# A maximum of their own for each batch's attention keys, with a common factor applied later

### Which function is being tuned?

```
x (2, 512, 128), cond_8 (2, 8)
c = sum of the top two of eight gelu MLPs per batch, by softmax(cond_8), + a shared gelu MLP      # 128 -> 512 -> 128
q, k, v = c @ Wq, c @ Wk, c @ Wv                    # 16 heads of 64
dash = (data * 64**-0.25) @ proj.T;  diag = sum(data**2) / 16
qf = (exp(dash_q - diag_q - max over features) + 1e-6) / 8
kf = (exp(dash_k - diag_k - max over everything, both batches) + 1e-6) / 8
kv = kf^T v;  num = qf kv;  den = qf . sum_n kf;  attn = num / den @ Wo
out1 = layernorm(c + attn);  enc = layernorm(out1 + elu(out1 @ W1 + b1) @ W2 + b2)
x = x + enc
x = x + top-2-of-8 gelu MLPs (x @ masked weights mixed by cond_8) + bias      # only the first 512 tokens' MLP input
```

### What was edited?

Each batch gets its own maximum (`kmx1`, `nkmx` with two columns). `k_exp 0-3` need only batch 0's. When the common maximum is known (`k_all`), ScalarE makes one factor per batch (`k_scale`), which multiplies the batch's G (for batch 0 by VectorE, `g_scale`) and its key sum. Batch 0's keys are projected into three banks (6, 7 and 4) while the others still serve the MLPs; the MLP output product of batch 1 ends after them. The key weights are loaded ahead of the last MLP's, some buffers move (`gl` to `prod`, G of batch 0 to banks 6 and 7), and all four lists are new.

```diff
     "tensor": """
...
-        c_in 22-23, c_out 19-20, fold_m 2, k_proj 0-1, c_out 21-23, k_proj 2-5, fold_m 3, k_proj 6-7, q_proj 0, k_max 0,
-        q_proj 1, k_max 1, q_proj 2, y_tok 1, q_proj 3-4, ks 0, g 0, q_tr 0, kvo 0, q_tr 1, attn 0-1, q_tr 2, q_proj 5,
-        q_tr 3, attn 2-3, ks 1, g 1, ln_norm 0, w1 0-3, q_proj 6, w2 0-3, q_proj 7, ln_norm 1, q_tr 4, c2 0, f_in 0,
...
+        c_out 16-18, c_in 20-23, k_proj 0-3, c_out 19-22, k_max 0, c_out 23, k_max 1, y_tok 0-1, k_proj 4-6, g 0,
+        fold_m 2-3, k_proj 7, q_proj 0, k_max 2, q_proj 1, k_max 3, q_proj 2-3, ks 0, kvo 0, q_proj 4, q_tr 0, attn 0,
+        q_tr 1, attn 1, q_tr 2, q_proj 5, q_tr 3, attn 2-3, ks 1, q_proj 6, g 1, ln_norm 0, w1 0-3, w2 0-3, q_proj 7,
+        ln_norm 1, q_tr 4, c2 0, f_in 0-1, kvo 1, f_in 2-3, q_tr 5, f_in 4-5, f_out 0-2, f_in 6-7, attn 4, f_in 8,
...
     "vector": """
...
-        c2_acc 2, c_in 11-16, c2_acc 3-4, c_in 17-19, fold_m 0, c2_acc 5-6, fold_m 1, y_tok 0, c_in 20-23, moe_coef 0,
-        k_proj 0-4, fold_m 2, k_proj 5, fold_m 3, k_proj 6-7, k_max 0-1, q_proj 0, k_max 2, q_proj 1, y_tok 1, c2_acc 7,
-        q_proj 2-3, ks 0, q_den 0-2, attn_sum 0, q_den 3, attn_sum 1, q_proj 4, attn_sum 2-3, ks 1, ln_stat 0, q_den 4,
-        ln_norm 0, ln_out 0, q_proj 5, w1 0-3, elu 0-3, q_proj 6, enc_sum 0, ln_stat 1, ln_norm 1, w_split 14, ln_out 1,
...
+        x_bias 0, c_in 17-19, c2_acc 4-6, c_in 20-21, fold_m 0, c2_acc 7, fold_m 1, k_proj 0-3, k_max 0, c_in 22-23,
+        k_max 1-2, y_tok 0, k_proj 4, y_tok 1, k_proj 5, moe_coef 0, k_proj 6, fold_m 2-3, k_proj 7, k_max 3, q_proj 0,
+        k_max 4, q_proj 1, k_max 5, q_proj 2, k_all 0, q_proj 3, g_scale 0, ks 0, q_den 0-1, attn_sum 0, q_den 2,
+        attn_sum 1, q_den 3, q_proj 4, attn_sum 2-3, ks 1, ln_stat 0, q_proj 5, ln_norm 0, q_proj 6, ln_out 0, q_den 4,
+        w1 0-2, elu 0-1, w1 3, elu 2-3, w_split 14, enc_sum 0, ln_stat 1, ln_norm 1, ln_out 1, c2 0, w_split 15,
...
     "gpsimd": """
-        w_split 1-3, c2_mask 0, w_split 4-11, y 0, k_proj 0-1, w_split 12-13, y 1, k_proj 2-7, q_proj 0-1, k_sum 0,
...
+        w_split 1-4, c2_mask 0, w_split 5-11, y 0, k_proj 0-3, y 1, w_split 12-13, k_proj 4-5, k_sum 0, k_proj 6-7,
+        q_proj 0-3, q_exp 0-3, k_sum 1, q_proj 4, ln_stat 0, q_proj 5, q_exp 4, ln_tok 0, ln_stat 1, q_exp 5,
...
+        def proj_bank(h, dd):
+
+            return bank[EARLY[(2 * h + dd) % 3]] if h < NH // 2 else bank[2 * (h % 2) + dd]
+
+        def proj_before(h, dd):
+
+            if h >= NH // 2:
+                if h < NH // 2 + 2:
+                    return (s_h, NI)
+                return (s_sq, h - 1) if not dd else (s_kdd, h - 1) if h - 2 < NH else (s_qc, h - 1 - NH)
+            job = 2 * h + dd - 3
+            if job < 0:
+                return ((s_m, 1), (s_m, 2), (s_yh, 1))[job + 3]
+            return (s_kdd, job // 2 + 1) if job % 2 else (s_sq, job // 2 + 1)
 
...
+            load_mlp(2)
+            load_mlp(3)
+            load_proj("wk")
+            load_mlp(4)
+            load_proj("wq")
...
                 elif name == "k_exp":
                     act.wait_ge(s_karg, i + 1)
-                    act.wait_ge(s_nkmx, 1)
-                    fn(kf[:, i, :], kf[:, i, :], ACT.Exp, bias=nkmx[:, :]).then_inc(s_kf, 1)
+                    b = i // TPB
+                    act.wait_ge(s_nkmx, b + 1)
+                    fn(kf[:, i, :], kf[:, i, :], ACT.Exp, bias=nkmx[:, b:b + 1]).then_inc(s_kf, 1)
+                elif name == "k_scale":
+
+                    act.wait_ge(s_nkall, 1)
+                    fn(kscale[:, :], nkmx[:, :], ACT.Exp, scale=-1.0, bias=nkall[:, :]).then_inc(s_ksc, 1)
                 elif name == "q_exp":
                     act.wait_ge(s_qarg, 2 * (i + 1))
                     fn(qf[:, i % 4, :], qf[:, i % 4, :], ACT.Exp).then_inc(s_qexp, 1)
                 elif name == "g":
                     for u in range(2):
                         act.wait_ge(s_G, 2 * i + u + 1)
-                        if i and u == 0:
+                        if i == 0:
+                            fn(G[:, u * HALF:(u + 1) * HALF], gbank[i][u][:, :], ACT.Copy).then_inc(s_Graw, 1)
+                            continue
+                        if u == 0:
+                            act.wait_ge(s_ksc, 1)
                             act.wait_ge(s_kvo, 2 * i)
-                        if u == 0:
                             act.wait_ge(s_epsy, i + 1)
-                        fn(G[:, u * HALF:(u + 1) * HALF], bank[4 + u][:, :], ACT.Identity, bias=epsy[:, i:i + 1]).then_inc(s_Gev, 1)
+                        fn(G[:, u * HALF:(u + 1) * HALF], gbank[i][u][:, :], ACT.Identity, scale=kscale[:, i:i + 1],
+                           bias=epsy[:, i:i + 1]).then_inc(s_Gev, 1)
...
                 elif name == "fold_m":
 
                     kind, u = folded[i]
-                    if i < 2:
-                        pe.wait_ge(s_voev, H // 4 - 1 + i)
-                    else:
-                        pe.wait_ge(*((s_yk, 1) if i == 2 else (s_m, i - 1)))
+                    pe.wait_ge(*((s_voev, H // 4 - 1 + i) if i < 2 else (s_Graw, i - 1)))
                     for a in range(4):
                         ins = mm(fbank[i % 2][:, a * P:(a + 1) * P], (wkT if kind == "mk" else wqT)[:, 4 * u + a, :], projbd[:, :],
                                  start=True, stop=True)
@@ -747,8 +782,8 @@
                     if i == 0:
                         pe.wait_ge(s_const, 2)
                     pe.wait_ge(s_yh, i + 1)
-                    pe.wait_ge(s_m, len(folded) if i else 1)
-                    tiles(fbank[i], lambda j: yT[:, i * S + j * P:i * S + (j + 1) * P]).then_inc(s_ytr, 1)
+                    pe.wait_ge(*((s_yk, 1) if i else (s_nkmx, 1)))
+                    tiles(bank[4], lambda j: yT[:, i * S + j * P:i * S + (j + 1) * P]).then_inc(s_ytr, 1)
                 elif name in ("k_proj", "q_proj"):
                     q = name == "q_proj"
                     if i % TPB == 0:
@@ -758,39 +793,40 @@
                         if i == 0:
                             pe.wait_ge(*ready(("wq" if q else "wk", u)))
                             pe.wait_ge(*ready(("mq" if q else "mk", u)))
-                        if h < 2:
-                            pe.wait_ge(s_h, NI)
-                        else:
-                            pe.wait_ge(s_sq, h - 1)
-                            pe.wait_ge(*((s_kdd, h - 1) if h - 2 < NH else (s_qc, h - 1 - NH)))
...
+                        pe.wait_ge(*proj_before(h, 0))
+                        mm3(proj_bank(h, 0)[:, :], y, lambda k: block(("wq" if q else "wk", u), k), True, True).then_inc(s_pj, 1)
+                        pe.wait_ge(*proj_before(h, 1))
+                        mm3(proj_bank(h, 1)[:, :], y, lambda k: block(("mq" if q else "mk", u), k), True, True).then_inc(s_dd, 1)
                 elif name == "k_max":
 
-                    if i == 0:
-                        pe.wait_ge(s_kmx1, 1)
-                        pe.wait_ge(s_m, len(folded))
-                        pe.wait_ge(s_yk, 1)
-                        nc.tensor.transpose(bank[6][0:1, 0:P], kmx1[:, 0:1], ident[:, :]).then_inc(s_kmt, 1)
+                    b, back = divmod(i, 2)
+                    if back == 0:
+                        pe.wait_ge(s_kmx1, b + 1)
+                        if b == 0:
+                            pe.wait_ge(s_const, 2)
+                        pe.wait_ge(*((s_yk, B) if b else (s_sq, NH // 2)))
+                        nc.tensor.transpose(bank[4][0:1, 0:P], kmx1[:, b:b + 1], ident[:, :]).then_inc(s_kmt, 1)
                     else:
-                        pe.wait_ge(s_kmx, 1)
-                        mm(bank[6][:, P:P + 1], minus[0:1, :], kmx[0:1, 0:1], start=True, stop=True).then_inc(s_kmb, 1)
+                        pe.wait_ge(s_kmx, b + 1)
+                        mm(bank[4][:, P:P + 1], minus[0:1, :], kmx[0:1, b:b + 1], start=True, stop=True).then_inc(s_kmb, 1)
                 elif name == "g":
 
                     pe.wait_ge(s_kf, (i + 1) * TPB)
-                    pe.wait_ge(s_yk, B)
+                    pe.wait_ge(s_yk, i + 1)
                     if i:
                         pe.wait_ge(s_ksev, 2 * i + 2)
+                    else:
+                        pe.wait_ge(s_sq, NH // 2)
                     for u in range(2):
                         for j in range(TPB):
                             n = i * TPB + j
-                            ins = mm(bank[4 + u][:, :], yk[:, n, :], kf[:, n, u * HALF:(u + 1) * HALF], start=(j == 0), stop=(j == TPB - 1))
+                            ins = mm(gbank[i][u][:, :], yk[:, n, :], kf[:, n, u * HALF:(u + 1) * HALF], start=(j == 0), stop=(j == TPB - 1))
                         ins.then_inc(s_G, 1)
                 elif name == "ks":
 
                     pe.wait_ge(s_kfs, (i + 1) * (TPB - 1))
-                    pe.wait_ge(*((s_qT, 2 * TPB) if i else (s_yk, B)))
+                    pe.wait_ge(*((s_qT, 2 * TPB) if i else (s_m, len(folded))))
```

(109 more changed lines are left out.)

32 lines of the change are left out of this document (4 added, 28 removed).

### What does the profiler show before the change?

The page is one execution under the profiler, slowest core; times in us unless marked ns, Lnnn a source line. Parts: engine busy times, 40 slices in busy tenths (PEclk is TensorE's granted clock), DMA queues, the critical chain, the costliest instruction groups (busy, mean ns, idle before and its releaser), DMA issues.

```text
span 247.4 us, 3133 instructions
## 1 busy us (share of the span) xinstructions
PE 227.0 (92%) x1011; PEld 157.6 (64%) x1011; DVE 164.2 (66%) x310; ACT 126.4 (51%) x206; POOL 99.0 (40%) x74
## 2 busy tenths in 40 slices
PE   3899999999999999789689898967999999999993
PEld 0467676668686888564379644943777667555851
DVE  2563362326595997999999998977947244826735
ACT  3523163228434446990398244758197235257630
POOL 2220541205428756898877767135512002400010
PEclk9999999999999999999999999995699999999999
DMA  5499945210010000000350016500001020100002
GB/s 154 146 200 219 340 160 170 85 42 5 0 45 0 0 3 0 0 0 0 127 216 5 0 32 203 180 0 3 0 0 42 3 85 0 42 3 1 0 0 85
DMA packets 16672, 16.06 MB, mean 65 GB/s; under 512 B 1272, under 2 KB 13048, under 8 KB 16528
## 3 DMA queue, kind: packets, MB, share of 16 engines
q1 hardware_dynamic: 16656, 15.86, 22.1%
HBM read 15.32 MB, written 0.54 MB: 64 GB/s over the span
## 4 chain that ended last, share of the span: by engine, by line
PE 78%; DVE 16%; issue 2%; DMA 1%; POOL 1%; SPq 0%; POOLq 0%
PE bank L686 13%; PE bank L687 12%; PE bank L688 12%; PE bank L869 11%; PE bank L723 8%; PE bank L823 6%; PE bank L692 4%; PE bank L788 3%; DVE qdiag L981 2%; DVE qmx L979 2%; DVE qmd L983 2%; PE bank L733 2%; PE bank L844 1%; PE bank L804 1%; PE bank L743 1%
## 5 line engine op out<-in xcount | busy, mean ns | idle before, releaser
L686 PE MATMUL bank<-xy,wring 128*128 128x512 f32 x78 | 39.8, 510 | 2.6 <-issue 1.7
L581 ACT ACTIVATE qf<-bank 128x512 f32<-128x512 f32 x40 | 24.0, 603 | 30.2 <-PE bank L688 29.6
L526 POOL TENSOR_TENSOR wring<-fbuf,wring 128x512 fp32r<-128x512 f32 x13 | 16.7, 1299 | 46.1 <-ACT wring L581 46.1
L581 ACT ACTIVATE hs<-bank 128x512 f32<-128x512 f32 x32 | 18.9, 598 | 30.9 <-PE bank L688 23.8
L687 PE MATMUL bank<-xy,wring 128*128 128x512 f32 x78 | 31.7, 406 | 0.0
L688 PE MATMUL bank<-xy,wring 128*128 128x512 f32 x78 | 31.5, 404 | 0.0
L869 PE MATMUL bank<-hs,dring 128*128 128x512 f32 x64 | 30.2, 592 | 0.0
L686 PE MATMUL bank<-wring,xy 128*128 128x512 f32 x64 | 26.5, 414 | 2.6 <-ACT qf L581 2.6
L581 ACT ACTIVATE sq<-bank 128x512 f32<-128x512 f32 x32 | 19.2, 601 | 15.0 <-PE bank L688 14.7
L559 POOL TENSOR_TENSOR prod<-qf,ksB 128x1024 f32<-128x1024 f32 x8 | 19.8, 2486 | 15.3 <-ACT qf L581 15.0
L920 DVE SCALAR_TENSOR_TENSOR hs<-bank,rt_w,qf 128x512 f32<-128x512 f32 x16 | 11.9, 749 | 20.8 <-PE bank L688 15.5
(11 more groups left out here) (129 smaller groups left out, 434.3 us busy)
## 6 DMA issues: line engine op xcount, KB each, us to landing
dring<-in_moe_w SPq DMA_DIRECT2D x8, 256.0 KB, 2.6
kf<-ce_scratch SPq DMA_DIRECT2D x1, 2048.0 KB, 8.9
kf<-in_moe_w SPq DMA_DIRECT2D x8, 256.0 KB, 4.7
fbuf<-in_skill_gate SPq DMA_DIRECT2D x4, 256.0 KB, 7.4
fbuf<-in_skill_up SPq DMA_DIRECT2D x4, 256.0 KB, 7.1
dring<-in_skill_down SPq DMA_DIRECT2D x4, 256.0 KB, 5.5
xT<-in_xT SPq DMA_DIRECT2D x2, 256.0 KB, 3.4
kf<-in_wvT SPq DMA_DIRECT2D x1, 512.0 KB, 5.6
```

What stands on the lines that cost most here:

```text
L526: g.tensor_tensor(block(key, 1), arrival(i)[0], block(key, 0).bitcast(F32), ALU.subtract).then_inc(s_w, 1)
L581: return nc.scalar.activation(out, in_, f, **k)
L686: mm(out, lhs(1), rhs(0), start=start, stop=False)
```

### How long did it take before?

| What | Before |
|---|---|
| median of 3 runs | 247.2 us (246.89 to 249.8) |
| the profiled execution: time, span | 249.15 us, 247.4 us |
| TensorE matmul busy | 227.0 us (92%), mean granted clock 0.979 |
| VectorE, ScalarE, GpSimd busy | 164.2, 126.4, 99.0 us |
| chain that ended last, by engine | TensorE 78%, VectorE 16% |
| one ScalarE copy of 128x512 (into qf) | 0.603 us |
| one GpSimd subtract of 128x512 (into wring) | 1.299 us |

### What was expected?

The prediction took VectorE to bound the kernel from the key projections on. Some 6.5 us leaving less 6 us coming gave a gain of half a microsecond to one; forecast 246.0 us, 239.5 to 252.5 us with 8 chances in 10.

### Did it help?

New time over old: 1.0265, so slower.

The changed kernel takes 255.12 us (4 runs, 254.45 to 255.23) against 248.44 us (246.89 to 249.80): the ratio is 1.0265, with a 95% interval of 1.0184 to 1.0346. It is slower, by about 6.7 us; whether by more than 2%, the interval leaves open.

What follows compares the result with a forecast made beforehand.

Steps and rivals of the forecast that it cites:

- The sum: Forecast's balance: some 6.5 us leave VectorE's crowded stretch, 6 us come, so a gain of half a microsecond to one.
- From the key projections on, VectorE sets the pace: Key projections onward: VectorE, busy 9.83 of 10 us between 110 and 120 us, holds up queries, attention and later work.
- What leaves the crowded stretch is worth 6.5 us: VectorE's crowded stretch: c2b accumulation moved, query operations shortened, keys begun about 1.5 us earlier; together some 6.5 us.
- The last accumulation into c2b: VectorE's crowded stretch: this operation moves out to the MLPs, taking 2.5 us with it.
- The eight query operations on 128x8: Queries: operations taking 1.47 us beside GpSimd's key sums take 0.17 us elsewhere; 2.5 us counted for several.
- the wait of 2.66 us: Keys: taken as VectorE's wait for batch 1's keys, 2.66 us, to be replaced and not removed.
- The chain from the last MLP products to batch 1's keys lies bare for about 2 us: Between both batches' keys: only two small transposes cover ScalarE's copies and GpSimd's subtraction; about 2 us of TensorE and VectorE bare.
- G ahead of the last key tile starves VectorE for about 2 us: Last key tile: batch 0's G, 7 us of TensorE, stands ahead of it; VectorE lacks work for about 2 us.
- Two scalings of G at 0.7 us each: Added work: two scalings of G, estimated at 0.7 us each like other evictions.
- The way to slower that had been named: Bare chain grows, clock falls behind it, costing 4 us more atop unhidden G: about 253 us; slower by over 2% had 0.23.

### Why was the prediction wrong?

The forecast was 246.0 us, no change to speak of; the kernel became slower, 255.12 us against 248.44, a ratio of 1.0265 (1.0184 to 1.0346). The sum itself, 6.5 us less 6, gives half a microsecond; the forecast took 1.2 us off the 247.2 us known then, which is little beside the miss.

**The main cause** is the new order of the lists, in two places that cost about alike, and behind it VectorE's scaling of G; the second maximum itself showed no net cost in the end. With the last MLP products, the routing coefficients and G put back around the keys, the ratio fell to 1.0124 (1.0051 to 1.0198). With only the lists behind batch 0's attention put back it fell to 1.0132 (1.0048 to 1.0217). With both it was 1.0107 (1.0022 to 1.0193), 249.88 us: the two don't add up. With both put back, and G of batch 0 scaled by ScalarE as it is evicted instead of by VectorE, the two maxima ran at 246.10 us, a ratio of 0.9858 (0.9774 to 0.9941).

These runs came from several chips and were granted different clocks. At about the same clock the loss goes down to nothing in two steps: the changed kernel took 254.45 to 255.23 us (clock 0.979 to 0.983) where the kernel before took 249.15 to 250.10 (0.979); with both parts of the lists back it was 248.99 and 249.74 us against 246.16 to 246.85 (0.993); with ScalarE's scaling as well 247.06 and 247.10 us (0.992 and 0.991) against 247.04 to 247.66 (0.991). The split between the parts isn't exact: taking out the early G with VectorE's scaling alone, under the changed lists, brought nothing that can be told (1.0241, 1.0171 to 1.0311).

**"From the key projections on, VectorE sets the pace": the step that failed first.** By the chain that the profile follows back from the end, TensorE set the pace through the keys in the kernel before, and VectorE only from 103.4 us on. The stretch on which the step rested, 110 to 120 us, lies in VectorE's part and says nothing of the keys. In the changed kernel TensorE, with one eviction of ScalarE at the end, kept the pace 8.8 us longer, until 112.2 us; 6.9 of these are G, and 1.2 are TensorE's own idle time between the keys of the two batches. What VectorE had from there to the queries' first normalisation became 4.2 us shorter (11.2 against 15.5 us), as the sum had meant it to, and yet that normalisation began 4.5 us later. The experts began at 177.88 us instead of 170.85.

**"What leaves the crowded stretch is worth 6.5 us": right in its pieces, even a little small.** The last accumulation into c2b took 0.34 us instead of 2.52. The eight query operations on 128x8 took 1.4 us together instead of 4.4, where 2.5 us had been counted. The keys began 2.6 us earlier (67.53 against 70.14 us), where 1.5 had been counted. But the wait of 2.66 us was not one for batch 1's keys: it stood in batch 0's, ahead of the third token tile.

**"The chain from the last MLP products to batch 1's keys lies bare for about 2 us": right, in size too.** VectorE waited 4.79 us there, 2.1 more than the 2.66 us that the sum took as replaced; TensorE waited 0.34 and 0.88 us. Batch 1's first key half came 2.1 us later than before although batch 0's came 2.6 us earlier. Covering the chain again, with the routing coefficients back ahead of the keys, in a kernel that already had G late, took the time from 254.31 to 251.47 us on the same chip.

**"G ahead of the last key tile starves VectorE for about 2 us": priced on the wrong engine.** VectorE's waits there came to 4.0 us (3.57, 0.27 and 0.16). But the cost is TensorE's: its 6.9 us of G set the pace there, where in the kernel before they had run beside VectorE's work, and the last key half came 10 us later. With G moved back alone the last key half and the first normalisation came 4.4 and 4.5 us sooner, yet the time fell only from 255.12 to 254.31 us (ratio 1.0223). An early station gained is not time gained: G then stood between the queries and the attention, VectorE waited 1.74 us for the attention's product, and the layer norm's output was only 2.1 us sooner.

**Left out of the sum: the routing coefficients.** They moved from ahead of the keys to behind key tile 5, and took 1.26 and 2.27 us there instead of 1.26 and 0.68. In the changed kernel they are not on the chain that the profile follows back, as VectorE waited for G behind them; with G moved back alone they are (91.39 to 94.81 us).

**"Two scalings of G at 0.7 us each": the size isn't fixed.** They took 1.73 us together in the changed kernel, 1.00 us with G moved back, and 3.03 us in the profiled run with both parts of the lists back, where TensorE waited 1.85 us for them.

**The other step that failed: the sum stopped at the keys and queries.** It put the new order behind the attention at nothing. There the layer norm's four operations took 4.04 us instead of 1.11, while GpSimd worked on queries and products, and 2.8 us of work on query tile 6 stood ahead of the layer norm's output: it fell from 2.9 us behind to 7.7 us behind within one stretch. Undoing this order alone returned nothing (255.18 us, ratio 1.0246), because the experts' lists had been arranged for it: TensorE then waited 2.64 us for a query tile. Undoing it together with those lists gave 250.97 us (ratio 1.0132). In that run's profile the experts began 1.1 us sooner than in the changed kernel and lasted 1.8 us less (73.61 against 75.42 us), so the larger share lies in the experts' stretch.

**The way to slower that had been named**, a bare chain with the clock at its lower level behind it, 253 us, gave the direction. The clock was not it: between 80 and 90 us, where the bare chain lies, it stayed at full speed. It fell to 0.83 between 120 and 130 us, after TensorE had waited 3.70 us until 121.01 us for VectorE, and to 0.89 between 150 and 160 us. The kernel before itself shows 0.64 between 170 and 180 us, the changed one 0.92 there, and the means are 0.980 after and 0.979 before.

### What carries over to other kernels?

When a change rewrites the order of every engine's list, read the diff of the lists to its end: here about half of the loss lay in lists behind the stretch that the idea was about. Before pricing a piece of work that moves, look at which engine the chain runs through at the new place: the 7 us of G lay off the chain beside VectorE's work and stood on it in full among TensorE's. Undo lists in whole stretches that belong together: here one piece, put back into lists arranged for another order, showed nothing. And try a new idea first in the old order: there the two maxima ran at 0.9858 of the kernel before (0.9774 to 0.9941), and at about the same clock neither slower nor faster. Its one added step, the scaling, belonged to an eviction that happens anyway, on the engine with room.

### What was not expected of the hardware?

One 128x128 operation of VectorE can take seven times as long as its neighbours while GpSimd works. The view of the layer norm's operation in the changed kernel, over all of its 16 executions (shortest, median, longest in ns):

```profile
L1098 DVE TENSOR_SCALAR tbuf<-tbuf,mv,rstd x16: 341/344/2382, 150.6 to 243.1; 128x128 f32<-128x128 f32 x16
```

and GpSimd's timeline at the same time:

```profile
150.80 1.08 POOL L582 TENSOR_TENSOR qf<-qf,qmd 128x512 f32<-128x512 f32 x1 [0.35 <-DVE qmd L1034]
151.84 2.34 POOL L588 TENSOR_TENSOR prod<-qf,ksB 128x1024 f32<-128x1024 f32 x1
```

The 2.38 us answer to GpSimd's product of 2.34 us; that it was a wait for the whole instruction, and not a slower pace, is read from these two lengths. VectorE's reductions are not stretched: two of 128x512 took 0.68 us each from 138.76 us on, while GpSimd added up keys, and the 128x8 operation behind them, with two inputs, took 1.03 us instead of 0.17. The Trainium skill, page "SBUF — State Buffer", section "Who interferes with whom", says that `tensor_scalar` operations of VectorE in a mode that uses two ports, and operations with two inputs in SBUF while GpSimd reads SBUF, contend for a port pair that GpSimd shares, that whoever has it keeps it for the whole instruction, and that `tensor_reduce` on trn2 never contends. The trace agrees: the stretched operations are of these two kinds, in the layer norm (2.38 us against 0.34), in G's scaling (3.03 us for two against 1.00) and in the 8x512 sum of the coefficients (2.27 us against 0.68 before).

The same kernel differs by its granted clock from run to run: the kernel before ran at a mean of 0.979 for 247.4 to 248.3 us of span and at 0.993 for 244.4 to 245.1 us. A single pair of runs could not have settled a difference of 1%, and even medians of four to seven runs gave a ratio of 0.9858 between two kernels that took about the same time at about the same clock.
